# VectorE's order in an attention and mixture-of-experts layer: rotary products, routing, maxima and small sums rearranged

**Trace summary.** How to read it: one execution, slowest core, us unless ns; L and a number is a source line. 1 busy time by engine, 2 the same in 40 slices (tenths; PEclk the granted TensorE clock), 3 DMA queues, 4 the chain that set the end, 5 groups by cost and what they waited for, 6 DMA issues and landing times. The chain is left out here.

```text
span 960.0 us, 22415 instructions
## 1 busy us (share of the span) xinstructions
PE 835.3 (87%) x8374; PEld 687.9 (72%) x8374; DVE 743.4 (77%) x2048; ACT 573.2 (60%) x1774; POOL 419.3 (44%) x371
## 2 busy tenths in 40 slices
PE   4798999998899989998999899989998988499475
PEld 2677788777777777777777777777777867367264
DVE  3488778788988898889888988898889866467255
ACT  2277667765776577657765776577657671035333
POOL 3353434436643664366436543654365323226400
PEclk9899999999999999999999999999999999889689
DMA  8452040205110302040000000000010099684376
GB/s 306 129 160 67 2 93 9 67 2 129 29 67 2 104 8 67 2 101 8 13 2 22 6 13 2 21 7 2 1 21 7 2 296 225 172 234 120 142 270 233
DMA packets 53306, 75.93 MB, mean 79 GB/s; under 512 B 10787, under 2 KB 45715, under 8 KB 53072
## 3 DMA queue, kind: packets, MB, share of 16 engines
q1 hardware_dynamic: 40304, 63.53, 21.5%
q10 hardware_dynamic: 7088, 6.88, 3.3%
q0 software_dynamic: 5808, 4.09, 1.5%
HBM read 52.33 MB, written 34.66 MB: 91 GB/s over the span
## 5 line engine op out<-in xcount | busy, mean ns | idle before, releaser
L613 ACT ACTIVATE probs_t<-tb 128x512 f32<-128x512 f32 x256 | 139.5, 601 | 188.4 <-PE tb L1346 188.2
L663 ACT ACTIVATE probs<-sc,neg_max 128x256 f32<-128x256 f32 x512 | 238.2, 506 | 16.1 <-DVE neg_max L810 15.6
L525 POOL TENSOR_TENSOR rope_a<-rope_a,rope_b 128x512 f32<-128x512 f32 x80 | 103.6, 1295 | 290.3 <-DVE rope_b L798 289.6
L804 DVE TENSOR_REDUCE row_max<-sc 128x4 f32<-128x1024 f32 x128 | 154.9, 1210 | 33.9 <-PE sc L1334 33.7
L1346 PE MATMUL tb<-ident,probs 128*128 128x128 f32 x1024 | 138.4, 277 | 14.4 <-issue 13.2
L1346 PEld LDWEIGHTS tb<-ident,probs 128*128 128x128 f32 x1024 | 112.5, 141 | 25.8 <-issue 17.3
L1360 PE MATMUL tb<-probs_t,v 128*64 128x256 f32 x1024 | 124.6, 385 | 0.0
L663 ACT ACTIVATION_READ_ACCUMULATOR probs<-sc,neg_max 128x1 f32 x512 | 122.2, 239 | 0.0
L1383 PE MATMUL op<-wo,heads_t 128*128 128x256 f32 x512 | 121.2, 380 | 0.8 <-DVE heads_t L833 0.8
L1334 PE MATMUL sc<-k_t,q_t 32*128 32x256 f32 x3072 | 110.6, 289 | 0.0
L1309 PE MATMUL pj<-ht_hi,w_hi 128*128 128x256 f32 x320 | 99.8, 312 | 9.2 <-DVE rope_b L798 7.4
(11 more groups left out here) (201 smaller groups left out, 1518.8 us busy)
## 6 DMA issues: line engine op xcount, KB each, us to landing
expert_rows_out<-zero SPq DMA_DIRECT2D x8, 1536.0 KB, 6.6
w_gate_up<-in_w_gate_up SPq DMA_DIRECT2D x16, 768.0 KB, 10.7
gathered<-expert_rows_out SPq DMA_DIRECT2D x8, 1536.0 KB, 8.0
w_down<-in_w_down SPq DMA_DIRECT2D x16, 384.0 KB, 13.0
expert_rows_in<-zero SPq DMA_DIRECT2D x1, 3264.0 KB, 12.9
mod_b<-modulation ACTq DMA_DIRECT2D x8, 384.0 KB
rows<-expert_rows_in SPq DMA_DIRECT2D x13, 192.0 KB, 7.7
w_raw<-in_wqkv SPq DMA_DIRECT2D x8, 256.0 KB, 8.2
```

The costliest lines, as they stand in the source:

```text
L525: nc.gpsimd.tensor_tensor(rope_a[:, job.par], rope_a[:, job.par], rope_b[:, job.par], ALU.add).then_inc(roped, 1)
L613: nc.scalar.activation(dst, tb[bank][:, :], ACT.Copy).then_inc(drained[bank], 1)
L663: nc.scalar.activation(probs[:, par, i, h], sc[:, h, i], ACT.Exp, bias=neg_max[:, par, h, i:i + 1], accum_out=row_sum[:, par, h, i:i + 1]) ...
L804: nc.vector.tensor_reduce(row_max[:, par, heads], sc[:, heads], AX.X, ALU.max).then_inc(row_max_done, 1)
```

**Old kernel.**

| what | value |
|---|---|
| measured time, median of 3 (range) | 961.85 us (961.16 to 962.04) |
| the profiled execution: its time, its span | 962.0 us, 960.0 us |
| TensorE matmul (PE) busy | 835.3 us (87%) |
| VectorE (DVE) busy, instructions | 743.4 us (77%), 2048 |
| ScalarE (ACT) busy | 573.2 us (60%) |
| GpSimd (POOL) busy | 419.3 us (44%) |
| PE, DVE, ACT busy from 60 to 640 us (580 us) | 536.95, 495.20, 397.30 us |

**Computes.**

```
# B=8 batches, S=256 tokens, M=256 wide; 32 query heads on 8 key heads, D=64; E=64 experts, K=6
h = layernorm(x) * (1 + ca) + sa
q, k, v = h @ Wq + bq, h @ Wk + bk, h @ Wv + bv
q, k = rope(q) * D**-0.25, rope(k) * D**-0.25           # rotary products
scores = where(|i - j| <= 128, q @ k.T, -1e9)
probs = softmax(concat([scores, sink]))[..., :-1]       # a sink logit per head
x = x + ga * ((probs @ v) @ Wo + bo)
h = layernorm(x) * (1 + cb) + sb
s = sigmoid(h @ gate_w); sb_ = s + bias                 # 8 groups of 8 experts
groups = top4(sum of the top2 of sb_ in each group); ids = top6(sb_ within these groups)
w = 2.5 * s[ids] / sum(s[ids])
routed = sum over a token's 6 experts of w * expert(h)  # CAP = 48 slots for each expert
shared = (silu(h @ ws_gate) * (h @ ws_up)) @ ws_down
out = x + gb * (routed + shared)
```

**Modification.** VectorE's rotary products of a step run together, and a step's routing operations come after them instead of between them. At l=5 the shared product is read after the first three slot operations. One operation negates the maxima of two heads, and one makes all sink arguments of a step; for this the small tiles lie as (token tile, head). A slot weight is made by one operation that multiplies, masks and sums, for each of the six ranks. VectorE makes the inverse sums ahead of the heads' product, ScalarE widens them at the start of its step and always has the first head's exponentials ahead of the third head's copy, and GpSimd moves the residual ahead of six scatters at l=7. The reciprocal for the shared gate moves from the start of l=4 to the end of l=3.

```diff
@@ GpSimd, step
-                if ffn and l == 7:
-                    scatter(b - 1, pairs[6:9])
                 if now:
                     rope_add(now)
...
-                if ffn and l == 7:
-                    scatter(b - 1, pairs[9:])
                 if 0 <= b < B - 1 and l == 7:
                     residual(pool, b)
+                if ffn and l == 7:
+                    scatter(b - 1, pairs[6:])
@@ ScalarE, step
                 now = unit(n, "first")
+                if exists(n - 1):
+                    widen_inverse(n - 1, 1 - par)
...
                 if exists(n - 1):
                     for h in range(2):
                         turned_probs(n - 1, h)
-                    widen_inverse(n - 1, 1 - par)
-                if exists(n) and l != 0:
+                if exists(n):
                     exps(n, par, 0)
...
                 if exists(n):
-                    if l == 0:
-                        exps(n, par, 0)
                     exps(n, par, 1)
@@ VectorE, maxima
-                for h in (2 * pair, 2 * pair + 1):
-                    nc.vector.tensor_scalar(neg_max[:, par, h], row_max[:, par, h], -1.0, k["neg_sink"][:, s, h:h + 1],
-                                            ALU.mult, ALU.min).then_inc(neg_max_done, 1)
-
-            def sink_exponents(n, s, par, pair):
-                dve.wait_ge(neg_max_done, R * n + 2 * pair + 2)
-                for h in (2 * pair, 2 * pair + 1):
-                    nc.vector.tensor_scalar(sink_arg[:, par, h], neg_max[:, par, h], k["sink"][:, s, h:h + 1], None,
-                                            ALU.add).then_inc(sink_arg_done, 1)
+                heads = slice(2 * pair, 2 * pair + 2)
+                nc.vector.scalar_tensor_tensor(neg_max[:, par, :, heads], row_max[:, par, :, heads], -1.0,
+                                               k["neg_sink"][:, s:s + 1, heads].to_broadcast((P, NT, 2)),
+                                               ALU.mult, ALU.min).then_inc(neg_max_done, 1)
+
+            def sink_exponents(n, s, par):
+                dve.wait_ge(neg_max_done, 2 * n + 2)
+                nc.vector.tensor_tensor(sink_arg[:, par], neg_max[:, par], k["sink"][:, s:s + 1].to_broadcast((P, NT, R)), ALU.add)\
+                    .then_inc(sink_arg_done, 1)
@@ VectorE, slot weights
-                wide = (P, K, E)
                 pick.ready()
-                pick(nc.vector.tensor_tensor(match[:], key[:, i:i + 1].to_broadcast(wide),
-                                             ktop[:, i, 0:K].unsqueeze(2).to_broadcast(wide), ALU.is_equal))
-                pick.ready()
-                pick(nc.vector.tensor_tensor(match[:], match[:], weight[:, i:i + 1].to_broadcast(wide), ALU.mult))
-                pick.ready()
-                pick(nc.vector.tensor_reduce(k["slot_weight"][:, bass.ds(fb * NT + i, 1)], match[:].unsqueeze(1),
-                                             AX.X, ALU.add))
+                pick(*[nc.vector.scalar_tensor_tensor(match[:, j], key[:, i], ktop[:, i, j:j + 1], weight[:, i],
+                                                      ALU.is_equal, ALU.mult,
+                                                      accum_out=k["slot_weight"][:, fb * NT + i, j:j + 1]) for j in range(K)])
@@ VectorE, routing: between the four rotary products (ffn_products) and after them (ffn_rest)
-                if l == 3:
-                    route_groups(fb, part)
-                if l == 4:
-                    route_experts(fb, part)
-                if l == 5:
-                    if part < 3:
-                        route_slots(fb, part)
-                    else:
-                        route_index(fb, 0)
-                if l == 6:
-                    route_weights(fb, part)
...
                 if l == 3:
+                    for part in range(4):
+                        route_groups(fb, part)
                     route_candidates(fb)
                 if l == 4:
+                    for part in range(4):
+                        route_experts(fb, part)
                     route_chosen(fb)
                 if l == 5:
-                    route_index(fb, 1)
-                    route_index(fb, 2)
+                    route_slots(fb, 0)
                     shared_out(fb)
+                    for part in range(1, 3):
+                        route_slots(fb, part)
+                    for part in range(3):
+                        route_index(fb, part)
                 if l == 6:
-                    route_weights(fb, 4)
+                    for part in range(5):
+                        route_weights(fb, part)
...
+                if l == 3:
+                    sigmoid_gate(fb)
@@ VectorE, step
+                if exists(n - 1):
+                    inverse_sums(n - 1, 1 - par)
                 if exists(n - 2):
                     heads_out(n - 2)
-                if exists(n - 1):
-                    inverse_sums(n - 1, 1 - par)
...
                 for pair in range(2):
                     if exists(n):
                         row_maxima(n, par, pair)
-                    if ffn:
-                        ffn_maxima(b, l, pair)
-                    if exists(n):
                         negate_maxima(n, s, par, pair)
-                        if pair == 1:
-                            sink_exponents(n, s, par, 0)
                 if ffn:
-                    ffn_maxima(b, l, 2)
+                    ffn_maxima(b, l)
                 if exists(n):
-                    sink_exponents(n, s, par, 1)
+                    sink_exponents(n, s, par)
```

More of the change, by code:

```diff
@@ L240, in attention @@
         more_expert_weights(nc, w, attention_end)
[L241 to L246, removed]
+        row_max = sb("row_max", [P, 2, NT, R])
+        neg_max = sb("neg_max", [P, 2, NT, R])
+        sink_arg = sb("sink_arg", [P, 2, NT, R])
+        sink_exp = sb("sink_exp", [P, 2, NT, R])
+        row_sum = sb("row_sum", [P, 2, NT, R])
+        inv_sum = sb("inv_sum", [P, 2, NT, R])
         gate_a = sb("gate_a", [P, 1, M])
@@ L643, in widen_inverse @@
                 act.wait_ge(inv_done, n + 1)
-                nc.scalar.activation(inv_wide[:],
-                                     inv_sum[:, par].rearrange("p h i -> p i h").unsqueeze(3).to_broadcast((P, NT, R, D)),
+                nc.scalar.activation(inv_wide[:], inv_sum[:, par].unsqueeze(3).to_broadcast((P, NT, R, D)),
                                      ACT.Copy).then_inc(inv_wide_done, 1)
@@ L660, in exps @@
             def exps(n, par, h):
-                act.wait_ge(neg_max_done, R * n + h + 1)
+                act.wait_ge(neg_max_done, 2 * n + h // 2 + 1)
                 for i in range(NT):
-                    nc.scalar.activation(probs[:, par, i, h], sc[:, h, i], ACT.Exp, bias=neg_max[:, par, h, i:i + 1],
-                                         accum_out=row_sum[:, par, h, i:i + 1]).then_inc(probs_done, 1)
+                    nc.scalar.activation(probs[:, par, i, h], sc[:, h, i], ACT.Exp, bias=neg_max[:, par, i, h:h + 1],
+                                         accum_out=row_sum[:, par, i, h:h + 1]).then_inc(probs_done, 1)
             def exp_sink(n, par):
-                act.wait_ge(sink_arg_done, R * (n + 1))
+                act.wait_ge(sink_arg_done, n + 1)
                 nc.scalar.activation(sink_exp[:, par], sink_arg[:, par], ACT.Exp).then_inc(sink_exp_done, 1)
@@ L803, in row_maxima @@
                 heads = slice(2 * pair, 2 * pair + 2)
-                nc.vector.tensor_reduce(row_max[:, par, heads], sc[:, heads], AX.X, ALU.max).then_inc(row_max_done, 1)
+                nc.vector.tensor_reduce(row_max[:, par, :, heads].rearrange("p i h -> p h i"), sc[:, heads], AX.X, ALU.max)\
+                    .then_inc(row_max_done, 1)
             def negate_maxima(n, s, par, pair):
                 dve.wait_ge(row_max_done, 2 * n + pair + 1)
-                for h in (2 * pair, 2 * pair + 1):
-                    nc.vector.tensor_scalar(neg_max[:, par, h], row_max[:, par, h], -1.0, k["neg_sink"][:, s, h:h + 1],
-                                            ALU.mult, ALU.min).then_inc(neg_max_done, 1)
-            def sink_exponents(n, s, par, pair):
-                dve.wait_ge(neg_max_done, R * n + 2 * pair + 2)
-                for h in (2 * pair, 2 * pair + 1):
-                    nc.vector.tensor_scalar(sink_arg[:, par, h], neg_max[:, par, h], k["sink"][:, s, h:h + 1], None,
-                                            ALU.add).then_inc(sink_arg_done, 1)
+                heads = slice(2 * pair, 2 * pair + 2)
[6 more added lines that the diff above has]
+                    .then_inc(sink_arg_done, 1)
             def inverse_sums(n, par):
@@ L1108, in shared_out, with ffn_maxima @@
                                         mod_b[:, 2:3].to_broadcast((P, NT, M)), ALU.mult).then_inc(pj_read, 4)
-            def ffn_maxima(b, l, place):
-                fb = b - 1
+            def ffn_maxima(b, l):
                 if l == 0:
```

(29 more changed lines are left out.)

**Estimate beforehand.** TensorE was taken to bind attention (busy 536.95 of 580 us). Its 40.5 us of waits on VectorE made 7.6 us a batch, about 49 us in some 6.5 batches; less about 30%, 34 us, for 928 us, range 914 to 944.

**Outcome.** New time over old: 0.9601, so faster.

The changed kernel took 925.06 us (median of 4, 919.27 to 933.63) against 961.94 us before on the same chip. The ratio is 0.9601, 95% interval 0.9559 to 0.9643; it leaves out the longest execution, 933.63 us, as a slow one.

The account below looks back on a forecast made before the run.

Parts of the forecast that it names:

- the 17.7 us of waits for the last rotary product: Attention, 150 to 650 us: TensorE waits 17.7 us for the one projection bank; rotary products in one piece take most.
- the 9.3 us for the shared product: Attention, 150 to 650 us: TensorE waits 9.3 us for the shared product's read, behind index operations; all of it goes.
- The wait at a turn of probabilities: Attention, 150 to 650 us: 8.9 us from the heads' bank's late release; should mostly go with the residual before six scatters.
- The exponentials' wait: Attention, 150 to 650 us: TensorE waits 4.6 us for the exponentials; this should mostly go.
- The merged maxima: Attention steps: merging saves some 0.7 us of VectorE a step, off the path elsewhere.
- The 30% given back: Attention steps with feed-forward work: about 30% of the 49 us given back for pile-up and earlier widening, leaving 34 us.
- a pile-up at the end of the feed-forward steps: Routing, index work and the gate's reciprocal (1.3 us) pile up at a step's end, ahead of the next heads' product.
- a late widening on ScalarE: ScalarE's widening of the inverse sums now stands ahead of its first copy, so a late VectorE holds both.

**Why the prediction was right, and which of its terms were not.**

The forecast was 928 us, and 925.06 us was measured. The mechanism was right: TensorE binds attention and waited for VectorE at a few fixed places, and most of these waits went. That the number came so close is in part luck. One of the waits that the forecast struck out stayed, and the merging of small operations, which it had put off the path, brought gains for which its sum has no term, in the first batch among them.

**The main cause.** Two parts of the change take TensorE's waits away, and each pays by itself. The first is the order: the four rotary products in one piece, routing behind them, and the shared product read after three short operations. This alone, put on the kernel before, gave 941.24 us against 960.41. The second is the merging of the small operations, above all of the negated maxima and the sink arguments: added to that order, together with the norm's statistics behind both pairs of maxima, it gave 919.48 us, 21.8 us less again. The remaining new orders gain nothing on top: with them the kernel takes 925.06 us. With the merging alone undone in the changed kernel it took 956.22 us. The lengths of the attention steps, summed over 53 steps with feed-forward work and the first batch, say the same: 715.0 us before, 697.2 with the order, 670.8 with the merging too, 678.9 in the changed kernel.

**Rotary products and the shared read: right, but not by the order alone.** The forecast said that the 17.7 us of waits for the last rotary product, in 500 us of the trace, would mostly go because the routing between the products was the delay, and that the 9.3 us for the shared product would go. Over the whole of attention they were 21.1 and 11.1 us, and became 2.0 and none. For the shared read the reason holds: the step that held it shrank from 14.97 to 11.93 us, and with the read alone put back behind the index work it took 14.85 us on average again, and the kernel 938.95 us. For the rotary products it is half of the reason. Between 120 and 720 us their waits were 20.5 us before, 10.7 with the new order alone, 13.6 in the changed kernel with the routing put back between the products, and 2.0 with both.

**The wait at a turn of probabilities: wrong.** The forecast said that the 8.9 us should mostly go, since GpSimd's residual now runs ahead of six scatters. Over attention 10.7 us became 13.3. The residual did come earlier, and VectorE's idle wait for it (9.5 us over attention) is gone. Counted from the start of l=0, the heads' product comes 13.58 us in and not 14.26. But TensorE gets there earlier still: its own wait for the exponentials at the end of l=0 is gone too, and l=0 takes 9.55 us and not 10.46. So the gain shows at l=0, and the wait at l=1 stays. The exponentials' wait went as forecast (4.6 us in the forecast, 5.4 over attention); with the order of products, routing and shared read alone it had stayed at 5.4.

One reason why the norm's chain is not shorter still is that GpSimd falls into it. The six scatters now run after the residual, and the splitting of a query into its two parts, which follows them on GpSimd, meets VectorE's norm. Three of the norm's operations were held up by GpSimd. VectorE in the changed kernel, from 244 to 252 us (start, duration):

```profile
244.32 1.64 DVE L947 TENSOR_SCALAR z<-var 128x2 int32<-128x2 int32 x1
...
246.91 1.27 DVE L957 SCALAR_TENSOR_TENSOR z<-z,var 128x2 f32<-128x2 f32 x1
...
249.00 1.19 DVE L955 TENSOR_TENSOR z<-y 128x2 f32<-128x2 f32 x1
...
251.01 0.68 DVE L830 TENSOR_TENSOR heads_t<-tb,sums_t 128x512 f32<-128x512 f32 x1
```

GpSimd in the same stretch:

```profile
244.62 1.31 POOL L202 TENSOR_TENSOR q_t<-rope_a,q_t 128x512 fp32r<-128x512 f32 x1
246.89 1.27 POOL L525 TENSOR_TENSOR rope_a<-rope_a,rope_b 128x512 f32<-128x512 f32 x1 [0.96 <-DVE rope_b L794]
248.90 1.27 POOL L202 TENSOR_TENSOR q_t<-rope_a,q_t 128x512 fp32r<-128x512 f32 x1 [0.74 <-ACT q_t L637]
```

and TensorE, which can turn the second head only when the heads' product has freed the bank:

```profile
251.79 0.63 PE L1331 MATMUL tb<-ident,probs 128*128 128x128 f32 x4 [1.98 <-issue]
```

In the kernel before two of the norm's operations were held up at this place:

```profile
255.76 1.27 DVE L962 SCALAR_TENSOR_TENSOR y<-z,y 128x2 f32<-128x2 f32 x1
...
257.86 1.19 DVE L960 SCALAR_TENSOR_TENSOR z<-z,var 128x2 f32<-128x2 f32 x1
```

There the heads' product came at 259.38 us, 3.80 us after its step's start; here it comes 251.01 - 246.99 = 4.02 us after. That the norm's chain makes this wait is shown by a run in which six of its operations were left out: the product came 1.96 us into the step, TensorE no longer waited at a turn at l=1, l=1 shrank by 16.7 us over seven batches, and the kernel took 913.27 us.

**The merged maxima: wrongly put off the path.** The forecast put their saving at 0.7 us of VectorE a step and gave it no place in the sum. The saving was 104.2 - 47.7 = 56.5 us over 64 steps, 0.88 us a step, and it is on the path: with every merged operation taken apart again the changed kernel took 956.22 us, 31 us more. Taking apart only the slot weights cost 10.4 us of time but at most 3.4 of the 29.0 us that the attention steps had lost, so some 26 us of these belong to maxima and sink arguments, by difference. The merging does not need the new order of the routing. With the routing put back between the products, the merging and the other orders still gave 938.66 us against 960.41. The first batch, which has no routing, shrank from 89.9 to 85.5 us when the merging was added. The two gains nearly add up: the attention steps lose 17.8 us by the order alone, 20.1 by all the rest alone, and 36.1 by both.

How the merging works is shown only in part. VectorE reaches its releases sooner because it has fewer operations; and where its small operations then lie, they meet GpSimd more or less often. In the first batch three operations of the square root took 1.19, 1.19 and 0.65 us before and 0.17 us each in the changed kernel, and the heads' product behind them came 4.60 us into its step before and 1.38 us after. How much of the gain is the shorter list and how much is fewer such meetings was not measured.

**The 30% given back: right in size by luck.** The forecast expected a pile-up at the end of the feed-forward steps and a late widening on ScalarE to cost about 15 us of 49. The pile-up is real: with the new order alone the heads' product came 2.49 us into l=6 and not 0.87, and l=6 lost 3.7 us. In the changed kernel l=6 stays at 66.6 us, but with the slot weights taken apart it took 68.5 us and with the shorter norm 70.1. What was left of the waits is something else, the 12.3 us at l=1, which the forecast had counted as gained. And 6.2 us were gained in the first batch, for which its sum has no term. The remaining new orders (inverse sums first, widening first, first exponentials early, residual early) do not pay in sum: with these alone put back the kernel took 919.48 us and its attention steps 8.1 us less, with 13.1 us gained at l=1 and 5.3 lost at l=0 and in the first batch. Without the merging they and the new place of the norm's statistics cost more: 956.22 us with them, 941.24 without. Which of them costs it was not tried apart.

**What to carry to other kernels.**

Where one engine binds, look for the waits of that engine, ask what the engine that releases them does just before, and move the release ahead of work that nobody waits for: one PSUM read that was moved 3.6 us earlier, ahead of slot and index operations, was worth 14 us here. Work moved to the end of a step stands ahead of the next step's first release, so look there for what such an order gives back. Do not put the saving of an engine at nothing because another engine binds: taking the merged small operations apart, 0.88 us of VectorE work a step for the most part, cost 31 us, since the binding engine waited behind that work at several places. Moving an engine's work is judged by what falls together afterwards, not by the wait that it removes: if the binding engine arrives earlier too, the next wait can stay as long as it was.

**What the runs showed of the hardware.**

The norm's small VectorE operations (two elements a partition, read from SBUF) take 0.16 us alone. In the changed kernel they take up to 1.71 us when a GpSimd elementwise operation of about 1.3 us is at work, and end with it: the one at 246.91 us ended at 248.18, the GpSimd operation at 248.16. In the run with the merged operations taken apart one took 2.91 us (345.52 to 348.43) across two GpSimd operations back to back (345.90 and 347.12, 1.28 us each). Not every VectorE operation is held. The rotary products, which read PSUM, keep a mean of 474 to 479 ns in every run. The norm's statistics, which read 256 elements from SBUF, took 0.75 us for two in the kernel before, from 250.42 us, beside a GpSimd operation from 250.32 to 251.61 us. The Trainium skill, page "SBUF — State Buffer", section "SBUF: two separate sides", says that VectorE and GpSimd share a pair of ports as an exclusive lock held for a whole instruction; for the norm's small operations the trace agrees. GpSimd's indirect scatters do not hold them: in the changed kernel twelve operations of the last norm, from 767.72 to 770.05 us, took 0.16 or 0.17 us each beside scatters from 767.77 to 768.74 and from 769.04 to 770.02 us.

The granted TensorE clock fell after the wait at l=1 in three of seven batches and not in the others. Stretches of the changed kernel (length, busy us and instructions of PE, PEld, DVE, ACT, POOL, then granted clock, DMA share, GB/s):

```profile
249.80:251.80 2.00, 0.03 (x2) 0.04 (x1) 1.86 (x8) 0.67 (x2) 0.37 (x1) 1.00 0.00 0
251.80:253.70 1.90, 1.90 (x17) 1.90 (x18) 1.87 (x2) 1.90 (x4) 0.88 (x1) 1.00 0.00 0
339.90:342.00 2.10, 0.12 (x2) 0.06 (x2) 1.96 (x8) 0.70 (x2) 0.45 (x1) 1.00 0.01 4
342.00:345.00 3.00, 3.00 (x16) 3.00 (x17) 2.97 (x3) 2.55 (x7) 1.93 (x2) 0.56 0.00 0
```

After 2 us of almost no matmuls the clock stayed at 1.00 once and was 0.56 over 3 us another time, mostly the lower of its two levels (1.2 and 2.4 GHz). The three steps take 15.5 us and three of the others 14.7, so a wait of 2 us cost 0.85 us more than itself there. What decides between the two was not found.

A sum over 64 elements by an operation with an accumulator costs two instructions, 0.27 us and a read of 0.08 us that overlap; six of them follow each other at 0.2 us, 1.2 us for six where none meets a GpSimd operation. The three wide operations that they replace took 0.55 us each where no GpSimd operation met them.
